# Edge counts and first projection in another order: two tiles turned and one projected ahead, the projection a block ahead of the counts

## Chip, core and metric

One core of a Trainium2 chip runs the whole program as one launch. The metric is the device time of an execution in microseconds; smaller is better. "Before" is the kernel as it stands, "after" the changed one.

## What is computed

A graph of 1250 nodes with 768 features and 20000 edges (sorted by destination) goes through two blocks, each of graph attention layers and a mixture of experts, with layer norms and residuals. The attention layer, cut to what matters here:

```python
def _gat_layer(x, W, attn_l, attn_r, bias, src, dst, num_heads, head_dim, use_elu):
    z = (x @ W).reshape(N, num_heads, head_dim)
    el = jnp.sum(z * attn_l, axis=-1)
    er = jnp.sum(z * attn_r, axis=-1)
    e = jax.nn.leaky_relu(el[src] + er[dst], NEG_SLOPE)
    m = jax.ops.segment_max(e, dst, num_segments=N)
    ex = jnp.exp(e - m[dst])
    denom = jax.ops.segment_sum(ex, dst, num_segments=N)
    alpha = ex / denom[dst]
    out = jax.ops.segment_sum(alpha[:, :, None] * z[src], dst, num_segments=N)
    out = out + z + bias.reshape(1, num_heads, head_dim)
    return jax.nn.elu(out) if use_elu else out
# layers 0 and 1: 12 heads of 64 columns; layer 2: one head of 768; layers 3 and 4: 4 heads of 512, one of 768
```

## The kernel before

The nodes are ten tiles (T) of 125 rows (P). Edges are not gathered: a dense matrix AT of edge counts (source tile, destination) and a bias matrix MB (a large negative number where there is no edge) are built once and used by all layers. A head then computes, for each of ten source tiles and each half of 625 destinations, an exponential over a dense 125 x 625 block, multiplies it by the counts (`weights`) and sums with TensorE (`sum_block`).

**Layer 0** builds the counts and projects in one stream of work. The prelude (`graph_begin`, `graph_begin_vector`, from L1018 and L1788) waits for five small inputs, counts the edges per destination tile on VectorE (the pass in L1798, eleven times), and works out a table of which groups of edges belong to which block. Then come ten blocks, b = 0 to 9. In a block VectorE makes one-hot matrices (`one_hots`, two comparisons per 125 edges, L1841 and L1842, four buffers), TensorE multiplies them into three banks (`graph_block`, opened in L1049, closed in L1057), ScalarE copies the block out, TensorE turns it in three pieces (`graph_turn`, L1066) and ScalarE stores the counts. After its comparisons VectorE normalizes tile b (`norm_a`, then ScalarE's square root `mid`, then `norm_b` with L1872), scores the projected tile b-3 (`score`, L1945 and L1949, twice each) and writes the bias row (`graph_bias`). TensorE's order between the close of a block and the next is: transposes of tile b-1 (L1095), the first half of the projection of tile b-2 (12 matmuls in L1106), turn 0, the second half, turns 1 and 2. Blocks 0 and 1 have no projection; tiles 8 and 9 are projected behind block 9. Behind that VectorE takes, for head 0, the maxima over the edges in three pieces (`max_part`, L2009: 4, 4 and 2 node tiles wide), each piece after `spread_el` (L1178) has spread the scores over the partitions with TensorE. The first rows of scores are spread by 20 tile columns (`spread_scores`, L1221), copied by ScalarE (L1602), the scores of all heads are turned (L1244), the exponent banks are opened (`open_blocks`, L1311), and head 0 begins; its first exponential is in L1671.

**Layer 1** has no counts to build: ten tiles are activated (L1909 to L1913), transposed, projected and scored in a loop, two tiles per round; then come the same maxima, spreads and openings. All maxima lie behind the loop: ten of the first piece, the score of tile 8, ten of the second, the score of tile 9, ten of the third.

**A head** in layers 0 and 1 is a sequence of 20 blocks j. VectorE computes the maxima of the next heads (L2038) and the weights (L2138). The sums of a half are divided in three steps at successive j (`finish_step`, L2146): L2153, L2158, then for the first half one product into a buffer (L2162), for the second half a sum of that buffer with z (L2165) and five fused operations, one per tile (L2168).

**Queues.** SyncE issues nearly all loads, in program order: the graph's five inputs, x tiles 0 and 1, two halves of the weights (L625), score vectors (L632). Each head's row of maxima is split into three parts by GpSimd (`part_rows`, L871) and goes through memory by SyncE (L692, L698). GpSimd also writes zeros to the expert output rows, seven transfers of 384 KB (L1001), ahead of everything.

The order of every engine is written out by hand; semaphores tie them.

## Time and profile before

| | |
|---|---|
| median of 3 runs | 2973.8 us (2970.6 to 2978.53) |
| profiled execution | 2971.53 us, its span 2969.9 us |
| TensorE matmul busy | 2693.4 us (91%) |
| weight loads | 1760.3 us (59%) |
| VectorE | 1778.6 us (60%) |
| ScalarE | 1144.1 us (39%) |
| GpSimd | 233.0 us (8%) |

The shares are means over stages with different limits, so a seam has to be read from its own rows. In the timeline a row gives the start, the duration (or, for merged instructions, the stretch that they cover) and, in brackets, how long the engine had been idle and what released it. The table of stretches gives for each stretch its length, then the busy time of matmuls, weight loads, VectorE, ScalarE and GpSimd with their instruction counts, the granted TensorE clock as a share of full speed, the mean share of the DMA engines and GB/s.

### The profile page before, as it was taken

Reading aid. Unit: us, or ns where it says so; the run is one execution under the profiler, and the core shown is the slowest. Engines: PE = TensorE matmul, PEld = TensorE weight load, DVE = VectorE, ACT = ScalarE, POOL = GpSimd, SP = SyncE. Lnnn points to the kernel's source line nnn. Section 1 sums busy time; section 2 is a strip of 40 time slices with the busy share of each in tenths; the row PEclk is TensorE's granted clock in tenths of the full one; section 3 lists DMA queues with packets and bytes.
Section 4 is the critical chain, followed back from the end, with each engine's and each line's share of the span. In section 5 each row is a group of like instructions: output and inputs, shape, how many; then the busy total and the mean of one; then the engine's idle time right before and its main releaser. Section 6 shows DMA issues by size and latency. Waiting matters only on the chain.

```text
span 2969.9 us, 38289 instructions
## 1 busy us (share of the span) xinstructions
PE 2693.4 (91%) x11765; PEld 1760.3 (59%) x11766; DVE 1778.6 (60%) x3595; ACT 1144.1 (39%) x1921; POOL 233.0 (8%) x316
## 2 busy tenths in 40 slices
PE   6998999999899998989689699789999899996996
PEld 4666555545555554656567344578887555565775
DVE  7887999966899996574411344686542334733111
ACT  1213999982499997220134111121111221201111
POOL 0000100100000100000011200000000000001332
PEclk9998999999999999999799899899999999997998
DMA  3000110010010101001355411112313110125655
GB/s 102 21 16 20 37 50 35 35 57 0 20 52 35 42 35 48 0 29 64 127 205 195 142 65 56 63 55 88 104 35 134 42 41 14 45 93 163 162 122 141
DMA packets 74212, 207.29 MB, mean 70 GB/s; under 512 B 11302, under 2 KB 24048, under 8 KB 71588
## 3 DMA queue, kind: packets, MB, share of 16 engines
q1 hardware_dynamic: 51189, 137.22, 12.8%
q0 software_dynamic: 15200, 49.29, 6.5%
q10 hardware_dynamic: 7700, 19.20, 1.8%
q8 instruction: 70, 1.15, 0.2%
q14 instruction: 53, 0.43, 0.0%
HBM read 153.93 MB, written 54.49 MB: 70 GB/s over the span
## 4 chain that ended last, share of the span: by engine, by line
PE 42%; DMA 6%; DVE 5%; issue 2%; ACT 1%; POOL 0%; ACTq 0%; SPq 0%; DVEq 0%; POOLq 0%
PE psum L1294 17%; PE psum L1106 11%; PE psum L1459 4%; PE psum L1468 4%; PE psum L1261 2%; DVE arena L1935 1%; DMA xn_rows<-arena 1%; DMA arena<-xn_rows,arena 1%; DVE arena L2125 1%; PE psum L1428 1%; PE psum L1394 1%; DMA arena<-y_rows,arena 1%; DMA arena<-raw 1%; PE psum L1095 0%; DMA arena<-in_L_w 0%
## 5 line engine op out<-in xcount | busy, mean ns | idle before, releaser
L1106 PE MATMUL psum<-arena 128*125 128x384 f32 (+1 forms) x1776 | 640.0, 518 | 4.4 <-ACT arena L1549 4.3
L1341 PE MATMUL psum<-arena 125*65 125x313 f32 (+1 forms) x1920 | 549.0, 426 | 1.6 <-DVE arena L2138 1.0
L1294 PE MATMUL psum<-arena 125*125 125x256 f32 (+3 forms) x2040 | 510.7, 411 | 4.8 <-DVE arena L2196 4.2
L1106 PEld LDWEIGHTS psum<-arena 128*125 128x125 f32 x1776 | 330.8, 189 | 282.6 <-issue 112.3
L1294 PEld LDWEIGHTS psum<-arena 125*125 125x125 f32 x2040 | 381.7, 188 | 123.7 <-DVE arena L2196 4.5
L2138 DVE SCALAR_TENSOR_TENSOR arena<-arena,edge_counts 125x625 f32<-125x625 f32 x480 | 378.9, 814 | 46.0 <-ACT arena L1671 46.0
L1341 PEld LDWEIGHTS psum<-arena 125*65 125x65 f32 x1920 | 260.5, 137 | 194.7 <-DVE arena L2138 10.2
L1671 ACT ACTIVATE arena<-psum,el 125x625 f32<-125x625 f32 x480 | 354.0, 780 | 52.9 <-PE psum L1327 19.9
L2038 DVE CUSTOM_DVE_ANT_0 arena<-arena,no_edge_bias 125x1250 bf16<-125x1250 f32 x250 | 365.1, 1460 | 12.8 <-ACT arena L1603 5.8
L1663 ACT ACTIVATE psum<-arena,el 125x625 f32<-125x625 f32 x480 | 357.2, 783 | 1.1 <-PE psum L1311 1.1
L1329 PE MATMUL psum<-row_parts,row_ones 128*125 128x313 bf16 (+1 forms) x920 | 211.0, 312 | 22.5 <-ACT psum L1663 8.9
L1935 DVE CUSTOM_DVE_ANT_0 arena<-arena 125x512 bf16<-125x512 f32 (+1 forms) x120 | 93.8, 782 | 192.7 <-ACT arena L1549 179.1
L1650 ACT ACTIVATE arena<-arena,el 125x625 f32<-125x625 f32 x120 | 97.5, 817 | 278.5 <-DVE arena L2125 278.4
L1459 PE MATMUL psum<-arena 128*128 128x128 f32 x1416 | 178.1, 287 | 13.8 <-issue 12.7
L1459 PEld LDWEIGHTS psum<-arena 128*128 128x128 f32 x1416 | 174.9, 202 | 23.2 <-issue 14.6
L1549 ACT ACTIVATE arena<-psum 125x384 f32 (+3 forms) x120 | 62.4, 524 | 315.6 <-PE psum L1106 311.6
L1329 PEld LDWEIGHTS psum<-row_parts,row_ones 128*125 128x125 bf16 x920 | 99.0, 135 | 140.2 <-ACT psum L1663 119.2
L1468 PE MATMUL psum<-arena 128*128 128x384 f32 x472 | 165.5, 498 | 14.6 <-ACT arena L1771 13.2
L2487 DVE TENSOR_TENSOR arena<-psum,arena 128x384 f32<-128x384 f32 x48 | 24.5, 553 | 194.7 <-POOLq L612 111.5
L1468 PEld LDWEIGHTS psum<-arena 128*128 128x128 f32 x472 | 87.2, 193 | 74.5 <-issue 25.3
L2180 DVE TENSOR_SCALAR small<-psum 125x1 f32<-125x1 f32 x60 | 9.3, 156 | 203.0 <-PE psum L1294 183.7
L1520 ACT ACTIVATE arena<-arena 125x768 f32<-125x768 f32 (+1 forms) x30 | 36.0, 1198 | 233.1 <-DVE arena L1880 155.7
(259 smaller groups left out, 2619.6 us busy)
## 6 DMA issues: line engine op xcount, KB each, us to landing
arena<-el_rows SPq DMA_DIRECT2D x45, 610.4 KB
arena<-in_L_ffn_W SPq DMA_DIRECT2D x16, 1152.0 KB, 8.6
arena<-in_L_w SPq DMA_DIRECT2D x16, 768.0 KB, 6.5
raw<-arena POOLq DMA_DIRECT2D x38, 250.0 KB, 3.1
y_rows<-arena SPq DMA_DIRECT2D x23, 384.0 KB, 2.6
arena<-raw SPq DMA_DIRECT2D x8, 1000.0 KB
arena<-in_x SPq DMA_DIRECT2D x20, 375.0 KB
xn_rows<-arena ACTq DMA_DIRECT2D x20, 375.0 KB
```

Of the source, the lines that this page charges most:

```text
L1106: ins = e.matmul(bank[0:P, 0:w], L.xt[u][:, k, :], L.w_sb[:, k, at:at + w], start=(k == 0), stop=(k == L.KT - 1))
L1294: ins = e.matmul(banks[2 + 2 * (j % 2) + c][0:P, 0:w], Ph[half][:, s, d * P:(d + 1) * P], (L.zh[u] if L.spill else L.z)[:, s, at:at + w], ...
L1329: ins = e.matmul(o[:, at:to], row_ones[:, :], row_parts[u][:, half * HALF + at:half * HALF + to], start=False, stop=True, skip_group_check ...
L1341: ins = e.matmul(o, L.z[:, s, h, :], Ph[half][:, s, at:to], start=(s == 0), stop=(s == T - 1))
L1459: ins = e.matmul(banks[6][:, ci * ST:(ci + 1) * ST], M.w1s[u][:, k, ci * 128:(ci + 1) * 128], M.xgt[:, k, :], start=(k == 0), stop=(k == C ...
L1468: ins = e.matmul(banks[2 + c][:, 0:C // 2], M.ht[:, ci, :], M.w2s[u][:, ci, c * (C // 2):(c + 1) * (C // 2)], start=(ci == 0), stop=(ci == ...
L1650: e.activation(L.e[j % 2], L.m[j % 2], ACT.Exp, bias=L.el2[:, s, bass.ds(h, 1)]).then_inc(L.e_ready, 1)
L1663: e.activation(block_exponents(j), L.erb[u][:, half * HALF:(half + 1) * HALF], ACT.Relu, bias=L.el8[:, s, bass.ds(h, 1)], scale=1.0 - SLOP ...
L1671: e.activation(L.ex[j % 4], block_exponents(j), ACT.Exp, bias=L.el2[:, s, bass.ds(h, 1)]).then_inc(L.e_ready, 1)
L1935: ins = e.tensor_tensor_reduce(L.sjunk[:, 0:L.D], zt, L.al_b[r][:, h, :], 1.0, 0.0, ALU.mult, ALU.add, L.elr[:, t, r * L.H + h:r * L.H + h ...
L2038: st.add(e.tensor_tensor_reduce(L.junk, L.elb[u], MB[:, t, :], 1.0, -3.0e38, ALU.add, ALU.max, mx[:, t:t + 1]))
L2138: e.scalar_tensor_tensor(out=Ph[half][:, s, :], in0=L.ex[j % 4], scalar=2.0, in1=counts, op0=ALU.min, op1=ALU.mult).then_inc(L.p_ready, 1)
```

## The change

Six things are changed together.

1. SyncE loads x tile 0 first, then the edge lists, identity and limits, node numbers, then x tile 1.
2. In the prelude VectorE normalizes tiles 0 and 1 between its counting passes, of which two become memsets; TensorE turns both tiles and projects tile 0 before the first block.
3. In block b TensorE projects tile b+1 and transposes tile b+2; the order is now first half of the projection, turn 0, transposes, second half, turns 1 and 2. VectorE normalizes tile b+2 and scores tile b in block b. Behind block 9 nothing is left to project.
4. The spreads of the first rows of scores are moved up, to before the last score, and split in two; in layer 1 nine of the ten maxima of the first piece move between the projections.
5. The second half of a head is finished with one product and one sum over both halves, in four steps instead of three.
6. GpSimd writes the zeros behind the row splits of layer 0.

```diff
         def graph_sync(e):
-            e.dma_start(ident[:, :], A["ident"]).then_inc(gs["in"], 16)
-            e.dma_start(iota, over(A["nodes"])).then_inc(gs["in"], 16)
-            e.dma_start(lim, A["group_limits"]).then_inc(gs["in"], 16)
             for j, name in enumerate(("dst", "src")):
                 e.dma_start(e_nat[j], A[name].rearrange("(j e) -> j e", j=GROUPS)).then_inc(gs["in"], 16)
+            e.dma_start(ident[:, :], A["ident"]).then_inc(gs["in"], 16)
+            e.dma_start(lim, A["group_limits"]).then_inc(gs["in"], 16)
+            e.dma_start(iota, over(A["nodes"])).then_inc(gs["in"], 16)
...
         def _(e):
+            load_first_tiles(e, layers[0], range(1))
             graph_sync(e)
-            load_first_tiles(e, layers[0], range(2))
+            load_first_tiles(e, layers[0], range(1, 2))
...
-            with e.Fori(MIN_TILES, MAX_TILES) as g:
-                e.dma_start(y_rows.rearrange("(g p) f -> p g f", p=ST)[:, g, :], A["no_outputs"]).then_inc(y_clear, 16)
...
-            for L in layers[0:3]:
+            gat_gpsimd(e, layers[0])
+            with e.Fori(MIN_TILES, MAX_TILES) as g:
+                e.dma_start(y_rows.rearrange("(g p) f -> p g f", p=ST)[:, g, :], A["no_outputs"]).then_inc(y_clear, 16)
+            for L in layers[1:3]:
                 gat_gpsimd(e, L)
...
-        def graph_begin(e):
+        def graph_begin(e, first_tiles, first_projection):
...
             ins.then_inc(gs["et_ready"], 1)
+            first_tiles()
             e.wait_ge(gs["ranges"], 1)
...
+            first_projection()
             e.wait_ge(gs["ranges"], 3)
...
+            def first_tiles():
+
+                transposes(0, 0)
+                transposes(1, 1)
+
+            def first_projection():
+
+                for c in range(2):
+                    e.wait_ge(L.w_in[c], L.since["w_in"][c] + L.totals["w_in"][c])
+                project(0, 0)
...
-                for b in range(T + 1):
-                    if b < T:
-                        graph_block(e, b, *told)
-                    if b >= 1:
+                for b in range(T):
+                    graph_block(e, b, *told)
+                    if b + 1 < T:
+                        project(b + 1, (b + 1) % 2, [0])
+                    graph_turn(e, b, 0)
+                    if b + 2 < T:
                         e.wait_ge(gs["at_sb"], 3 * b)
-                        transposes(b - 1, (b - 1) % 2)
-                    if b == 2:
-                        for c in range(2):
-                            e.wait_ge(L.w_in[c], L.since["w_in"][c] + L.totals["w_in"][c])
-                    if b >= 2:
-                        project(b - 2, b % 2, [0])
-                    if b < T:
-                        graph_turn(e, b, 0)
+                        transposes(b + 2, b % 2)
                     if b + 1 < T:
                         told = graph_span(e, b + 1)
-                    if b >= 2:
-                        project(b - 2, b % 2, [1])
-                    if b < T:
-                        if b >= 1:
-                            e.wait_ge(L.xt_ready, L.since["xt_ready"] + 2 + G * b)
-                        graph_turn(e, b, 1)
-                        graph_turn(e, b, 2)
+                        project(b + 1, (b + 1) % 2, [1])
                     if b == T - 1:
                         spread_el(range(0, 4))
-                spread_el(range(4, 8))
-                project(T - 1, 1)
+                        spread_el(range(4, 8))
+                    e.wait_ge(L.xt_ready, L.since["xt_ready"] + 2 + G * min(b + 3, T))
+                    graph_turn(e, b, 1)
+                    graph_turn(e, b, 2)
+                e.wait_ge(gs["at_sb"], 3 * T)
                 spread_el(range(8, T))
+                spread_scores()
+                spread_last_scores()
...
-            for b in range(T + 1):
+            st.add(e.memset(ge[:, 0:1], float(EP * PER)))
+            st.add(e.memset(ge[:, T:T + 1], 0.0))
+            for b in range(1, T):
+                if b in norm_steps:
+                    norm_steps[b]()
                 st.wait()
...
+                graph_begin_vector(e, st, {1: lambda: first_half(0), 4: lambda: second_half(0), 5: lambda: first_half(1),
+                                           8: lambda: second_half(1)})
...
                     one_hots(e, b, *told)
-                    e.wait_ge(L.x_in[u], L.since["x_in"][u] + 16 * (b // 2 + 1))
-                    norm_a(e, st, x, u, L.half_prep)
+                    if b + 2 < T:
+                        first_half(b + 2)
                     told, loads = [], graph_bounds(e, b + 1) if b + 1 < T else []
-                    if b == 3:
+                    if b == 0:
                         e.wait_ge(L.v_in, L.since["v_in"] + L.vectors)
-                    if b >= 3:
-                        score(b - 3, (b - 3) % 2, lambda r, told=told, loads=loads: told.append(loads[r]()) if loads else None)
-                    norm_b(e, st, x, x, u, L.mid, L.since["mid"] + b + 1, L.prepped)
+                    score(b, b % 2, lambda r, told=told, loads=loads: told.append(loads[r]()) if loads else None)
+                    if b + 2 < T:
+                        second_half(b + 2)
                     told += [load() for load in loads[len(told):]]
                     graph_bias(e, b)
-                score(T - 3, 1)
                 e.wait_ge(gs["bias"], T)
...
+                for t in range(4, T - 2):
+                    prep(t + 2, t % 2, t // 2 + 1)
+                    if t > 4:
+                        max_part(0, FIRST_PART[t])
+                    score(t, t % 2)
...
-                o = L.og[0][:, 0:HT * 64].rearrange("p (t f) -> p t f", t=HT)
-                if half == 0:
-                    e.tensor_tensor(o, sums[:, :, 0:64], rd.rearrange("p (t o) -> p t o", o=1).to_broadcast([P, HT, 64]),
-                                    ALU.mult).then_inc(L.out_done, 1)
+                if step == 2:
+                    e.tensor_tensor(L.scaled_sums[:, half * HT:(half + 1) * HT, :], sums[:, :, 0:64],
+                                    rd.rearrange("p (t o) -> p t o", o=1).to_broadcast([P, HT, 64]), ALU.mult).then_inc(L.out_done, 1)
                     return
-                st.add(e.tensor_tensor(L.z[:, 0:HT, h, 0:64], o, L.z[:, 0:HT, h, 0:64], ALU.add))
-                for d in range(HT):
-                    zh = L.z[:, half * HT + d, h, 0:64]
-                    ins = e.scalar_tensor_tensor(out=zh, in0=sums[:, d, 0:64], scalar=rd[:, d:d + 1], in1=zh, op0=ALU.mult, op1=ALU.add)
-                ins.then_inc(L.out_done, 1)
+                e.wait_ge(L.out_done, L.since["out_done"] + 2 + 2 * h + 2)
+                zh = L.z[:, :, h, 0:64]
+                st.add(e.tensor_tensor(zh, L.scaled_sums, zh, ALU.add))
```

## Rows read from the trace of the kernel before

**Rows 1.** Table of stretches in layer 0: us from:to, length, busy (instructions) per engine, clock, DMA
```profile
24.00:42.00 18.00, 15.05 (x67) 9.94 (x67) 13.43 (x41) 4.17 (x8) 0.00 (x0) 0.89 0.17 65
42.00:60.00 18.00, 15.72 (x79) 10.88 (x80) 15.46 (x48) 2.86 (x8) 0.00 (x0) 0.88 0.05 17
60.00:82.70 22.70, 22.70 (x108) 14.70 (x107) 17.52 (x54) 4.23 (x11) 0.00 (x0) 0.96 0.06 21
```

**Rows 2.** Timeline of the start: start us, us, engine, line, output, count, idle before
```profile
8.02 0.31 DVE L1790 MEMSET arena<- 125x300 uint32 x1 [7.87 <-DMA arena<-in_src]
...
17.43 0.23 PE L1027 MATMUL psum<-ident,arena 40*20 40x40 f32 x1 [6.49 <-DVE arena L1803]
...
23.97 1.30 PE L1049 MATMUL psum<-arena 125*125 125x418 bf16 x3 [5.84 <-issue]
...
35.54 0.28 PE L1057 MATMUL psum<-arena 125*125 125x1 bf16 x3
...
40.59 1.25 PE L1049 MATMUL psum<-arena 125*125 125x418 bf16 x3
```

**Rows 3.** Timeline from the last block's close to the first exponential
```profile
224.98 0.28 PE L1057 MATMUL psum<-arena 125*125 125x1 bf16 x3
...
263.93 0.17 DVE L2076 TENSOR_TENSOR small<-small 125x10 f32<-125x10 f32 x1
...
268.21 1.03 PE L1311 MATMUL psum<-row_ones 128*125 128x512 bf16 x4
...
274.51 1.46 ACT L1671 ACTIVATE arena<-psum,el 125x625 f32<-125x625 f32 x2
```

**Rows 4.** Table of stretches for one steady head
```profile
432.26:463.80 31.54, 30.38 (x131) 16.45 (x131) 31.09 (x54) 29.78 (x46) 3.65 (x4) 1.00 0.10 40
```

**Rows 5.** Timeline of one seam between two blocks, the close at 205.76
```profile
205.03 1.01 DVE L1859 BATCH_NORM_STATS2 small<-arena 125x6 f32<-125x384 f32 x2
...
205.76 0.28 PE L1057 MATMUL psum<-arena 125*125 125x1 bf16 x3
...
206.57 4.04 PE L1106 MATMUL psum<-arena 128*125 128x384 f32 x12
...
210.63 0.68 DVE L1872 TENSOR_SCALAR arena<-arena,small 125x768 f32<-125x768 f32 x1
...
215.41 0.70 PE L1049 MATMUL psum<-arena 125*125 125x418 bf16 x3
```

**Rows 6.** DMA issues by line, first 60 us: size, median us to landing
```profile
arena<-in_L_gnn_W SPq DMA_DIRECT2D x2, 1152.0 KB, 21.3
```

**Rows 7.** Timeline of the end of layer 1's projection
```profile
750.21 0.68 DVE L2009 CUSTOM_DVE_ANT_0 arena<-psum,no_edge_bias 125x500 bf16<-125x500 f32 x1 [0.34 <-DVE elr L1949]
...
753.37 0.49 ACT L1549 ACTIVATE arena<-psum 125x384 f32<-125x384 f32 x1 [3.38 <-PE psum L1106]
...
756.39 0.96 DVE L1945 TENSOR_TENSOR arena<-arena 125x768 f32<-125x768 f32 x1
...
775.26 0.17 DVE L2076 TENSOR_TENSOR small<-small 125x10 f32<-125x10 f32 x1
...
779.86 1.03 PE L1311 MATMUL psum<-row_ones 128*125 128x512 bf16 x4
...
783.58 0.78 ACT L1671 ACTIVATE arena<-psum,el 125x625 f32<-125x625 f32 x1 [0.92 <-PE psum L1327]
```

**Rows 8.** Timeline of a steady head, the finish of its second half
```profile
425.52 0.48 DVE L2165 TENSOR_TENSOR arena<-arena 125x320 f32 x1
...
425.93 1.04 DVE L2168 SCALAR_TENSOR_TENSOR arena<-psum,small,arena 125x64 f32 x5
```

**Rows 9.** Timeline, last row load of layer 0 and its first reader
```profile
622.91 0.23 SPq L698 DMA_DIRECT2D row_parts<-r_parts  x1
...
627.08 1.05 PE L1329 MATMUL psum<-row_parts,row_ones 128*125 128x313 bf16 x4
```

**Rows 10.** Table of stretches, a late projection with short waits of TensorE
```profile
1723.00:1746.00 23.00, 21.51 (x54) 9.51 (x54) 10.20 (x26) 3.77 (x8) 2.33 (x2) 1.00 0.27 85
```

More of the change, by code:

```diff
@@ L1172, in both, with spread, spread_scores, spread_last_scores @@
                     project(t, u)
+            def spread(column, t, bank, at):
+                return e.matmul(bank[0:P, at:at + P], L.elr[:, t, column:column + 1].to_broadcast([P, P]), ident[0:P, 0:P],
+                                start=True, stop=True)
+            def spread_scores():
+                e.wait_ge(L.z_ready, L.since["z_ready"] + RING + NC * T)
+                e.wait_ge(L.scored, L.since["scored"] + 2 + T - 1)
+                for t in range(8):
+                    spread(1, t, banks[t // 4], t % 4 * P)
+                for t in range(8):
+                    ins = spread(L.H, t, banks[2 + t // 4], t % 4 * P)
+                ins.then_inc(L.r_spread, 1)
+            def spread_last_scores():
+                for n, column in enumerate((1, L.H)):
+                    for t in (8, 9):
+                        ins = spread(column, t, banks[4], (2 * n + t - 8) * P)
+                ins.then_inc(L.r_spread, 1)
+                e.wait_ge(L.row1_sb, L.since["row1_sb"] + 1)
             def spread_el(tiles):
@@ L1203, in gat_tensor @@
             else:
-                with e.Fori(1 if L.late else 0, HT - 2) as i:
+                with e.Fori(1 if L.late else 0, HT - 3 if L.batched else HT - 2) as i:
                     for u in range(2):
                         both(2 * i + u, u, False)
+                if L.batched:
+                    both(4, 0, False)
+                    spread_el(range(0, 4))
+                    both(5, 1, False)
                 both(T - 4, 0, False)
-                spread_el(range(0, 4))
+                if not L.batched:
+                    spread_el(range(0, 4))
                 both(T - 3, 1, False)
@@ L1794, in graph_begin_vector @@
             e.wait_ge(gs["float"], 2)
-            for b in range(T + 1):
+            st.add(e.memset(ge[:, 0:1], float(EP * PER)))
[3 more added lines that the diff above has]
+                    norm_steps[b]()
                 st.wait()
@@ L2010, in max_part @@
                                                   ALU.add, ALU.max, part[g][:, t:t + 1]))
+            if not L.late and L is not layers[0]:
+                prep(0, 0, 0)
+                prep(1, 1, 0)
+            if L is layers[0]:
+                prepare_with_graph()
+            elif L.batched:
+                with e.Fori(0, HT - 3) as i:
+                    st.enter(i, 6 + (8 if L.prep == "ln" else 2))
+                    for u in range(2):
+                        prep(2 * i + 2 + u, u, i + 1)
+                        score(2 * i + u, u)
+                    st.leave(HT - 3)
+                for t in range(4, T - 2):
[3 more added lines that the diff above has]
+                    score(t, t % 2)
+            else:
+                for t in range(T - 2):
+                    prep(t + 2, t % 2, t // 2 + 1)
+                    score(t, t % 2)
             if not L.batched and L.inner is not None:
                 e.memset(L.z_ones, 1.0).then_inc(L.ones, 1)
-            max_part(0, range(T))
-            score(T - 2, 0)
+            max_part(0, FIRST_PART[T - 2] if L is layers[1] else range(T))
+            if L is not layers[0]:
+                score(T - 2, 0)
             max_part(1, range(T))
-            score(T - 1, 1)
+            if L is not layers[0]:
+                score(T - 1, 1)
             st.add(e.tensor_scalar(L.el2, L.elr[:, :, 0:L.H], SLOPE, None, ALU.mult))
@@ L2244, in batched_head @@
                     weights(h, j)
-                    if not first and 0 <= j - FINISH_AT_BLOCK < 3:
+                    if not first and 0 <= j - FINISH_AT_BLOCK < 4:
                         finish_step(h - 1, 1, j - FINISH_AT_BLOCK)
@@ L2302, in gat_vector @@
                     batched_head(L.H - 2 + u, u, L.H // 2 - 1, False, u == 0, False)
-                for step in range(3):
+                for step in range(4):
                     finish_step(L.H - 1, 1, step)
```

110 lines of the change are left out of this document (48 added, 62 removed).

## Prediction

> **What bounds the kernel now.** The change touches the first 1200 us of the span: layer 0 (edge counts, first projection, attention) and layer 1. I read the table of stretches first, then the timeline of each seam, because which engine ends a wait last differs from seam to seam.
>
> In layer 0 TensorE is the bound from about 60 us on: it is busy all of 60.0 to 82.7 us, while before that it stands idle for 2 to 3 of 18 us and is granted only 0.89 and 0.88 of its clock [rows 1]. Ahead of it lies a prelude that belongs to VectorE: it waits 7.87 us for the edge lists, counts edges in eleven passes (about 0.7 us each: 17.43 - 8.02 = 9.4 us, less some 1.6 for what stands around them), hands over the ranges at 17.43 us, and TensorE begins its first block at 23.97 us [rows 2]. Behind the blocks lies a tail: the last block closes at 224.98 us, the first weights' exponential runs at 274.51 us, 49.5 us later [rows 3]. In a steady head VectorE bounds: busy 31.09 of 31.54 us, ScalarE 29.78, TensorE 30.38 [rows 4].
>
> **Part 1: start of layer 0.** VectorE's prelude gains two normalizations. One costs 1.44 us for the first half (1.01 for the statistics at 205.03, some 0.4 for two small operations behind them) and 0.84 us for the second (a reciprocal of 0.16 and the 0.68 us of line 1872) [rows 5]; two are 4.6 us; their square roots run on ScalarE while VectorE counts. Two counting passes become memsets, minus 1.4 us, plus 0.2 for these [rows 2]. One tile of x (375 KB) now stands ahead of the edge lists, but 2.7 MB of zeroing leaves the queues; the lists took 7.87 us, I put the new wait at plus 0.4 us and keep minus 1 and plus 2.5 as bounds. Sum plus 3.8: ranges at 21.2 us.
>
> TensorE then projects tile 0 before the first block. It can start at 21.9 us, half a microsecond behind the ranges as now. Twelve matmuls take 3.9 us at the full clock (4.04 as shown) [rows 5], so 24 take 7.8 us, and 15.6 at half clock. TensorE has been idle before, so the first part is at half clock; I take 10 us. The weights landed 21.3 us after their issue, about 25 us, with the zeroing beside them [rows 6]; without it they should be there by 17, and if they were not, this adds up to 3 us. VectorE's table and the register loads (17.43 to 23.97 in the old order, 6.5 us [rows 2]) lie under the projection. The first block starts at 32.1 instead of 23.97 us, bounds 29.5 and 37.
>
> **Part 2: the blocks.** From 23.97 to 224.98 are 201.0 us. Between the close of a block and the start of the next, TensorE spends 5.05 us in blocks 0 and 1, which project nothing (35.54 to 40.59) [rows 2], and 9.65 us in the seven others (205.76 to 215.41) [rows 5]. That is 77.7 us; 123.3 us are the counts themselves. Of these the half clock in the first three stretches costs 18 x 0.11 + 18 x 0.12 + 22.7 x 0.04 = 5.0 us [rows 1]. With a projection in every early block there is no idle spell there: counts 118.3 us.
>
> What a seam costs in the new order is the point on which most hangs. Now the transposes of a tile stand first in the seam and their tile was normalized a whole block earlier. After the change half of the projection comes first, then turn 0, then the transposes of tile b+2, which VectorE normalizes in this same block: comparisons, first half, score of tile b (four operations of 0.96 us [rows 7]), second half. From the rows: VectorE ends the comparisons at 205.03; the normalized tile is finished at 210.63 + 0.68 = 211.31 us, 5.55 us behind the close at 205.76 [rows 5]. TensorE, without the 0.67 us of transposes in front (which end where the matmuls of 206.57 begin), would be through projection half and turn at 205.76 + 0.3 + 3.9 + 0.4 = 210.4 us. It waits 1.1 us, and with the restart the seam becomes 10.9 us instead of 9.65. This holds for b = 0 to 7; b = 8 has no transposes, 9.0 us. Together 8 x 10.9 + 9.0 = 96.2 us. The new last close: 32.1 + 118.3 + 96.2 = 246.6 us, 21.6 us later than now.
>
> **Part 3: tail of layer 0.** Tiles 8 and 9 are no longer projected behind the last block, and their scores no longer wait for that. VectorE: score of tile 9 to close + 3.3, bias row 0.8, twenty maxima of 500 columns at 0.6 us (ten and the step behind them lie between 750.21 and 756.39 [rows 7]), 0.5 for the scalings, ten of 250 columns, which I put at 0.34: the first maximum is ready at close + 21.0. It is ready now at 263.93 + 0.17 = close + 39.1 [rows 3]. Then the blocks for the exponents are opened. Now this waits until 268.21, 4.1 us, for 40 spread matmuls, their copies and the transposes of scores; in the new order these run under the maxima. From there to the first exponential stay the 6.3 us of 268.21 to 274.51, plus 0.5 because TensorE now comes out of a longer idle spell at half clock [rows 3]. Tail: 21.0 + 0.1 + 6.8 = 27.9 us instead of 49.5, minus 21.6. Layer 0 up to its first exponential: **plus 21.6 minus 21.6, zero**.
>
> **Part 4: finish of a head.** The second half's finish is a sum of 0.49 us and five fused operations, 1.04 us together: 425.52 to 426.97, 1.45 us [rows 8]. New are one product of 320 columns (0.49 us) and one sum of 640. A product of 768 columns takes 0.96 [rows 7], one of 320 takes 0.49, so 640 take 0.83. Pipelined 1.2 us: 0.25 saved, less some 0.05 for the waits of a fourth step: 0.2 us. VectorE is the bound in ten heads of each layer (in the last ones it has no more maxima to compute and ScalarE leads); TensorE and ScalarE leave 1.2 us of room per head. 20 x 0.2 = **minus 4.0 us**, bounds 0 and minus 5.
>
> **Part 5: layer 1.** Nine of the ten maxima of the first kind move forward between projections. VectorE gets 1.8 us more in each of three tiles where it has about 1 us of room; the activations behind them, and so the projection of tile 8, come some 2 us later. Now that projection's second half is copied at 753.37 + 0.49 = 753.9, and the score of tile 8 starts at 756.39, held by the ten maxima alone [rows 7]; 2 us later it would be copied at 756, so the score starts at 756 either way, and the 6 us of maxima are gained only to be waited for. What is gained lies behind: the first maximum is ready at 775.26 + 0.17 us, the opening waits until 779.86, 4.4 us, for spreads and transposes [rows 7] that now run before the last score. Against that, TensorE is then less busy and its next matmuls may run at half clock: from opening to exponential 3.7 us here [rows 7], 6.3 in layer 0 [rows 3], one table load of which is layer 0's own; I take 1 us. **Minus 3.4 us**, bounds minus 5 and 0.
>
> **Part 6: the zeroing moved.** GpSimd now issues its seven transfers of 384 KB behind the last row split of layer 0. SyncE's load of that row is issued at 622.91 us and its first reader runs at 627.08 [rows 9]; of these 4.2 us the load itself takes most. The Trainium skill says, in Trainium Kernel Development and Optimization (Key Constraints), that transfers of all queues share the same 16 engines and interleave; by that the small load is slowed, not barred. I take **plus 0.5 us**, bounds 0 and 4.
>
> **Sum.** 0 - 4.0 - 3.4 + 0.5 = -6.9 us. Against the profiled execution (2971.53 us, span 2969.9) that is 2964.6; the median of the runs is 2.3 us above it, so 2973.8 - 6.9 = **2966.9 us**.
>
> **Rivals.**
> *No wait in the seam.* If the normalized tile is ready when TensorE asks (a shorter score path, or a later close than I read), the seam stays at 9.65 us: 8 x 1.25 = 10 us less, 2956.9. Against it speaks that every duration in the chain is in the rows and that VectorE's order is fixed.
> *The clock falls in the seam: slower.* The mechanism has its place in the new wait of 1.1 us before each transposes. If it let the clock drop, the second half of the projection (3.9 us) would take 7.8: 8 x 3.9 = 31 us more, 2998. It decides from the first block in which the clock is lost there. For it speaks the 0.89 and 0.88 of the early blocks [rows 1], against it the stretch 1723 to 1746 us, 1.5 us idle in 23 and a clock of 1.00 [rows 10]. The Trainium skill describes this rule in TensorE: Matmul & The Clock Gate (A second HAM failure mode): frequent short idle spells between groups of matmuls can make the clock swing between its levels. The row of 1723 us does not show it.
> *The start is dearer.* Edge lists or weights land late, and the first projection runs at half clock throughout: first block at 36 us, 4 us more, 2971.
> *The edits do not do what they say.* ScalarE takes over in the heads and the cold clock eats layer 1: only -0.5 is left, near 2973.
>
> **Chances.** Forecast 0.50 (own range 2963 to 2971), no wait in the seam 0.22, dear start 0.14, no effect 0.08, clock 0.06. A measurement of this kernel tells about 0.3%, 8.9 us, from no change, that is below 2964.9 or above 2982.7. The rival without the wait and a third of the forecast lie below: faster 0.38. Slower is the clock and a little of the late start: 0.07. Range for 8 in 10: 2955 to 2976.
>
> **What would show it.** In the new trace: first block's matmuls near 32 us; seams of 10.9 us with TensorE waiting about 1.1 us for line 1872; clock 1.00 from the second block on; last close near 247 and first exponential near 274 us; head period 31.3 us; in layer 1 the opening right behind the first maximum. Wrong if the seams are 9.7 us, if the first block is beyond 35 us, or if the row load of 622.91 is late and its reader waits.

## The result, and the profile after

Before 2974.7 us (2968.7 to 2979.3, 15 runs), after 2982.8 us (2979.5 to 2987.9, 15 runs): ratio 1.0031, 95% interval 1.0023 to 1.0039. The change makes the kernel 8 us slower, at the edge of what a measurement tells; 2966.9 was forecast, with a range up to 2976. The profiled execution took 2987.7 us, 4.9 us above the median of its kernel, so rows below can be some microseconds worse than the usual run. Medians and ratios leave out two executions in the chip's slower state (3055.6 us of finish_later, 3570.4 us of the kernel before).

Busy time in the changed kernel:

```profile
span 2986.1 us, 38105 instructions
...
PE 2687.8 (90%) x11765; PEld 1754.9 (59%) x11766; DVE 1776.5 (59%) x3497; ACT 1145.3 (38%) x1921; POOL 239.1 (8%) x316
```

The timeline of the start, against [rows 2]:

```profile
11.96 0.31 DVE L1820 MEMSET arena<- 125x300 uint32 x1 [11.81 <-DMA arena<-in_nodes]
...
24.52 0.23 PE L1033 MATMUL psum<-ident,arena 40*20 40x40 f32 x1 [0.37 <-DVE arena L1837]
...
25.24 10.72 PE L1113 MATMUL psum<-arena 128*125 128x384 f32 x24
35.80 0.70 PE L1056 MATMUL psum<-arena 125*125 125x418 bf16 x3
```

VectorE waits 11.81 us for the inputs instead of 7.87. From there on the prelude is the forecast one: ranges 12.6 us behind its start (12.8 forecast), projection 10.7 us (10), first block right behind it, at 35.8 instead of 32.1.

One seam, against [rows 5], with VectorE's last step of the normalization, and TensorE's waits from 35 to 247 us (us in total, times, longest):

```profile
120.25 0.28 PE L1064 MATMUL psum<-arena 125*125 125x1 bf16 x3
120.39 4.12 PE L1113 MATMUL psum<-arena 128*125 128x384 f32 x12
124.34 0.60 PE L1073 MATMUL psum<-ident,arena 125*125 125x125 f32 x4
...
125.12 0.68 DVE L1906 TENSOR_SCALAR arena<-arena,small 125x768 f32<-125x768 f32 x1
...
125.90 0.83 PE L1102 MATMUL psum<-ident,arena 125*128 125x125 f32 x6 [0.96 <-ACT edge_counts L1526]
127.98 4.11 PE L1113 MATMUL psum<-arena 128*125 128x384 f32 x12 [1.26 <-ACT arena L1547]
131.93 0.82 PE L1073 MATMUL psum<-ident,arena 125*125 125x125 f32 x6
132.58 0.70 PE L1056 MATMUL psum<-arena 125*125 125x418 bf16 x3
```

```profile
PE psum L1113 <- ACT arena L1547: 10.2, 8, 1.4
PE psum L1102 <- ACT edge_counts L1526: 7.8, 8, 1.0
```

The forecast wait is there, eight times 0.97 us. It ends with the normalized tile (125.80), though the trace names ScalarE's copy, which had ended at 125.57. Behind the transposes stands a second one, eight times 1.27 us, which the forecast does not have: from 120.25 to 132.58 the seam takes 12.3 us, not 10.9. In two of the eight seams the clock fell as well: the table of stretches shows 0.87 for one, where the second half of the projection took 5.80 us instead of 4.11.

```profile
95.40:108.20 12.80, 10.60 (x38) 0.87 0.10 31
```

```profile
101.91 5.80 PE L1113 MATMUL psum<-arena 128*125 128x384 f32 x12 [1.24 <-ACT arena L1547]
```

Tail of layer 0 and end of layer 1's projection, against [rows 3, 7]:

```profile
265.25 0.28 PE L1064 MATMUL psum<-arena 125*125 125x1 bf16 x3
...
286.35 1.94 PE L1333 MATMUL psum<-row_ones 128*125 128x512 bf16 x4 [7.54 <-DVE small L2126]
...
293.55 1.57 ACT L1701 ACTIVATE arena<-psum,el 125x625 f32<-125x625 f32 x2
...
789.30 0.17 DVE L2126 TENSOR_TENSOR small<-small 125x10 f32<-125x10 f32 x1
...
789.61 1.05 PE L1333 MATMUL psum<-row_ones 128*125 128x512 bf16 x4 [1.74 <-DVE small L2126]
...
791.68 4.49 PE L1349 MATMUL psum<-ident,small 125*125 125x125 f32 x24 [0.91 <-ACT psum L1693]
```

The last close is 40.3 us later than before (21.6 forecast), the first exponential 19.0 us later (0). In layer 1 the opening now stands right behind the first maximum. The steady head, against [rows 4, 8] (a head and its DVE and POOL rows where the finish ends):

```profile
417.50:449.14 31.64, 30.22 (x131) 16.53 (x131) 31.20 (x51) 29.82 (x47) 3.87 (x4) 1.00 0.11 41
```

```profile
443.12 1.41 POOL L883 CAST arena<-arena 10x125 bf16<-10x125 f32 x1 [27.55 <-ACT arena L1669]
...
445.12 1.02 DVE L2216 TENSOR_TENSOR arena<-arena 125x640 f32 x1
446.07 0.89 DVE L2188 SCALAR_TENSOR_TENSOR arena<-arena,edge_counts 125x625 f32<-125x625 f32 x1
446.88 1.66 DVE L2088 CUSTOM_DVE_ANT_0 arena<-arena,no_edge_bias 125x1250 bf16<-125x1250 f32 x1
```

The period is 31.6 us as before (31.57 for 400.69 to 432.26), not 31.3. The new sum takes 1.02 us instead of 0.83, beside GpSimd's split of the row. So the heads give nothing: from the first copy of the sums to the last, layer 0 takes 353.6 us in both kernels. Against before, the copies of the sums lie 17.3 us later at both ends of layer 0, 13.0 to 13.2 in layer 1, and the span ends 16.2 us later.

### The profile page after: what moved, and what is told of

Read it like the earlier page. It is cut to its first block, busy times and chain, and to the rows that moved or that the text cites. A ratio compares the mean times of both kernels' runs of the same rounds, so it can differ in the third digit from the quotient of the medians.

```text
span 2986.1 us, 38105 instructions
## 1 busy us (share of the span) xinstructions
PE 2687.8 (90%) x11765; PEld 1754.9 (59%) x11766; DVE 1776.5 (59%) x3497; ACT 1145.3 (38%) x1921; POOL 239.1 (8%) x316
## 4 chain that ended last, share of the span: by engine, by line
PE 39%; DMA 7%; DVE 6%; issue 2%; ACT 1%; POOL 0%; DVEq 0%; SPq 0%; ACTq 0%; POOLq 0%
PE psum L1316 17%; PE psum L1113 11%; PE psum L1481 3%; PE psum L1490 3%; PE psum L1283 2%; DMA out_x<-arena 2%; DVE arena L1980 1%; DMA xn_rows<-arena 1%; DMA arena<-xn_rows,arena 1%; DVE arena L2175 1%; PE psum L1416 1%; DMA arena<-y_rows,arena 1%; PE psum L1450 1%; DMA arena<-raw 1%; DMA arena<-in_L_w 1%
## 5 line engine op out<-in xcount | busy, mean ns | idle before, releaser
L1701 ACT ACTIVATE arena<-psum,el 125x625 f32<-125x625 f32 x480 | 354.0, 780 | 54.6 <-PE psum L1349 21.2
L1693 ACT ACTIVATE psum<-arena,el 125x625 f32<-125x625 f32 x480 | 357.2, 783 | 11.6 <-PE psum L1333 11.6
```

Source lines behind the costliest of these rows:

```text
L1693: e.activation(block_exponents(j), L.erb[u][:, half * HALF:(half + 1) * HALF], ACT.Relu, bias=L.el8[:, s, bass.ds(h, 1)], scale=1.0 - SLOP ...
L1701: e.activation(L.ex[j % 4], block_exponents(j), ACT.Exp, bias=L.el2[:, s, bass.ds(h, 1)]).then_inc(L.e_ready, 1)
```

## The experiments

Medians in us, the ratio against the kernel before, timed beside them:

| kernel | median | ratio, 95% interval |
|---|---|---|
| changed | 2982.8 | 1.0031, 1.0023 to 1.0039 |
| span_first | 2969.5 | 0.9986, 0.9976 to 0.9995 |
| norm_early | 2958.1 | 0.9952, 0.9938 to 0.9965 |
| inputs_old | 2983.8 | 1.0038, 1.0024 to 1.0051 |
| finish_alone | 2973.2 | 0.9997, 0.9988 to 1.0006 |
| finish_later | 2990.3 | 1.0059, 1.0045 to 1.0072 |
| maxima_back | 2988.1 | 1.0054, 1.0041 to 1.0067 |
| zero_start | 2964.8 | 0.9976, 0.9964 to 0.9988 |
| split_start | 2961.4 | 0.9961, 0.9949 to 0.9974 |
| warm_open | 2955.6 | 0.9949, 0.9936 to 0.9961 |
| warm_joins | 2951.4 | 0.9922, 0.9908 to 0.9936 |
| best | 2954.0 | 0.9929, 0.9915 to 0.9943 |
| before_joins | 2967.6 | 0.9978, 0.9969 to 0.9987 |

**The second wait of the seam: span_first.**

```diff
                     graph_turn(e, b, 0)
+                    if b + 1 < T:
+                        told = graph_span(e, b + 1)
                     if b + 2 < T:
                         e.wait_ge(gs["at_sb"], 3 * b)
                         transposes(b + 2, b % 2)
                     if b + 1 < T:
-                        told = graph_span(e, b + 1)
                         project(b + 1, (b + 1) % 2, [1])
```

> The changed kernel with one move on TensorE: the three register loads of the next block's range stand ahead of the wait for the normalized tile and its transposes instead of behind them. Theory (the second gap of 1.24 us in each of 8 seams, ahead of the second half of the projection, is these loads, which nothing covers since the transposes were made to wait): that gap vanishes, the seam from a block's close to the next block's first matmul goes from 12.35 to about 11.1 us, 8 x 1.24 = 9.9 us less, some 2973 us against 2982.8 of the changed kernel. Rival (TensorE waits there for ScalarE's copy of the transposed tile, which the trace names as the releaser): the gap and 2983 us stay.

Measured 13.3 us less than the changed kernel. The first wait stays, the second is gone; the seam is 10.84 us (112.98 to 123.82):

```profile
118.63 0.83 PE L1102 MATMUL psum<-ident,arena 125*128 125x125 f32 x6 [0.95 <-ACT edge_counts L1527]
119.30 4.04 PE L1113 MATMUL psum<-arena 128*125 128x384 f32 x12
...
123.82 0.34 PE L1056 MATMUL psum<-arena 125*125 125x418 bf16 x1
```

So the second wait was the three register loads. The releaser that the trace names there, ScalarE's copy, was only the last event before it. The nine seams are 15.5 us shorter in this trace (95.9 for 111.4 us): 12.1 by the loads, 1.51 in each of eight, where the expectation had the gap of 1.24 alone, and the rest by the clock, which was 1.00 in all blocks of this run, where the changed kernel lost 3.3 us in two seams.

**Both waits of the seam: norm_early.**

```diff
-                    score(b, b % 2, lambda r, told=told, loads=loads: told.append(loads[r]()) if loads else None)
-                    if b + 2 < T:
-                        second_half(b + 2)
+                    def behind(r, b=b, told=told, loads=loads):
+                        if loads:
+                            told.append(loads[r]())
+                        if r == 0 and b + 2 < T:
+                            second_half(b + 2)
+                    score(b, b % 2, behind)
```

> The changed kernel with VectorE's second half of the normalization of tile b+2 moved from behind the four score operations to behind the first of them, where ScalarE's root is there (root at 121.99, product ends 121.92). Theory (TensorE's wait for the normalized tile opens both gaps of the seam, 0.97 and 1.24 us, and the clock falls only behind them): no gap in the 8 seams, seam 12.35 to about 10.1 us, 8 x 2.2 = 18 us less, and with the dips of the clock (two of 1.7 us in the profiled run) some 2962 to 2965 us; granted clock 1.00 in every block from 60 us on. Rival (the clock falls whatever the seam does, or VectorE's one-hot masks become late): less than 12 us gained.

Measured 24.7 us less than the changed kernel, 15.2 us less than the kernel before. The normalized tile is there 1.9 us before its transposes, the seam is 9.70 us (110.35 to 120.05), as before's 9.65, with no wait, and the clock is 1.00 over 46 to 241 us (0.98 in the changed kernel):

```profile
112.32 0.68 DVE L1906 TENSOR_SCALAR arena<-arena,small 125x768 f32<-125x768 f32 x1
```

```profile
114.88 0.80 PE L1102 MATMUL psum<-ident,arena 125*128 125x125 f32 x6
115.52 4.04 PE L1113 MATMUL psum<-arena 128*125 128x384 f32 x12
...
120.05 0.70 PE L1056 MATMUL psum<-arena 125*125 125x418 bf16 x3
```

The register loads stand where they stood in the changed kernel, and cost nothing: what exposes them is the blocked wait ahead of them. 8 x 2.65 us of seams are 21.2; most of the rest is clock.

The clock fell in exactly two of the eight seams in each of the four traced kernels that have both waits (the changed one, inputs_old, maxima_back, finish_later: seams of 14.0 to 14.2 us, not always the same two), and in none where the second wait or both are gone.

**The start: inputs_old and zero_start.** inputs_old issues ident, nodes, limits, dst and src first and then both tiles of x. zero_start is norm_early with the zeroing back at the head of GpSimd's program.

> The changed kernel with the five graph inputs issued ahead of both feature tiles, in the old order; the zeroing of the scratch rows stays late. Theory (the first tile of 375 KB ahead of them and the node numbers last cost 3.9 us of VectorE's start): VectorE's first operation at 8.0 to 8.5 instead of 11.96 us; the first tile lands behind them, near 10, so 0 to 1 us is waited for it; first block at 32 to 33 instead of 35.8 us, 2979 to 2980 us. Rival (the landing goes by the bytes in flight from all queues, W and the attention vectors too, and not by the order of the small inputs): first operation stays near 12 us and nothing is gained.

Measured: nothing gained. VectorE starts at 7.97 us and then waits for the tile:

```profile
7.97 0.31 DVE L1819 MEMSET arena<- 125x300 uint32 x1 [7.82 <-DMA arena<-in_src]
...
12.82 1.02 DVE L1892 BATCH_NORM_STATS2 small<-arena 125x6 f32<-125x384 f32 x2 [3.75 <-DMA arena<-in_x]
```

The first normalization begins at 12.82 instead of 13.05 us. The prelude needs the inputs and the tile within a microsecond of each other, about 900 KB, and in either order these are there at 12 to 12.6 us. The first block came 1.6 us earlier (34.2): the ranges by 0.7 (23.86 for 24.52), and the projection took 9.8 instead of 10.7 us. The last close is still 1.6 us earlier (263.64 for 265.25), as the seams cost the same 111.4 us; behind it the joins of the first head ran at half clock for longer (4.47, 4.52 and 4.49 us for 4.92, 4.35 and 2.88), and the first copy of the sums comes at 325.47 as in the changed kernel (325.40). The five runs spread over 8.6 us, so a gain of 1.6 would not be seen in their median.

> The norm_early kernel with the seven DMAs that zero the scratch rows back at the start, as in the kernel before. The prediction's step (moving them costs 0 to 4 us at the row load they stand ahead of) against what the trace of the changed kernel shows (no wait at that row load): if moving them cost nothing in the heads, the head offsets stay flat. At the start they add 2.75 MB beside W (21.3 us to landing with them, 16.8 without), so the first projection, which starts at 25.1 us and needs W whole, starts at 25.5 to 27 us or has its second half late: 0 to 2 us more, 2958 to 2960 us. Rival (they delay the tile of features too): first operations on VectorE later than 11.8 us, 2961 us or more.

```profile
17.86 0.31 DVE L1819 MEMSET arena<- 125x300 uint32 x1 [17.71 <-DMA arena<-in_nodes]
...
40.92 0.70 PE L1055 MATMUL psum<-arena 125*125 125x418 bf16 x3
```

The rival, and dearer than it had it: the inputs 6.1 us later than in norm_early (17.71 for 11.64), the first block 5.4, the end of layer 1 5.0, the median 6.7 us. The seven DMAs delay the inputs as soon as these stand behind a tile; in the kernel before they did not (7.87 us, zeroing and all). So moving the zeroing gains 5 to 7 us in the new order, where the prediction had it cost 0.5.

**The first projection split: split_start**, norm_early with project(0, 0, [0]) ahead of the ranges' transposes.

> The norm_early kernel with the first half of the first tile's projection put ahead of TensorE's two transposes of the ranges, where TensorE is idle from 24.15 and in parts from 19.3 us. Theory (W is there at about 21 us and the projection, 10 us in front of the first counts, is what starts them late, while VectorE's first masks are ready at 31.5): the ranges' transposes about 1.5 to 2.5 us later, table and masks with them, first block at 33 to 34 in place of 35.5 us, 1.5 to 3 us less, 2955 to 2957 us. Rival (W lands later than 22 us, so the half projection only pushes the ranges back by its own 5 us): first block at 36 us or later, no gain.

```profile
23.32 5.10 PE L1114 MATMUL psum<-arena 128*125 128x384 f32 x12
28.36 0.20 PE L1034 MATMUL psum<-ident,arena 40*20 40x40 f32 x1
...
34.86 0.74 PE L1057 MATMUL psum<-arena 125*125 125x418 bf16 x3 [1.71 <-issue]
```

It starts only at 23.32, behind the second tile's transposes, pushes the ranges back by 4 us, and the masks come at 35.07: the first close is at 46.36 instead of 45.11 us. The median is 3.3 us above norm_early. The half projection was no use in that place. Not all of the 3.3 us need be its doing: at the end of layer 0 the two traces are level again, and in layer 1 the opening's joins ran at half clock in this one (4.49, 4.52 and 3.93 us), which cost 4.4 us.

**The finish of a head: finish_alone and finish_later.** finish_alone is the kernel before with scaled_sums and the four steps; finish_later moves the 640-column sum from block 10 to 13.

> The kernel before with the finish step of a head alone changed (one sum of 640 columns in place of one of 320 and five fused ones of 64). The prediction expected 4.0 us of it. Theory now (the sum of 640 takes about 0.95 us of VectorE's time in place of the expected 0.75, against 1.37 of the two old ones less the 0.40 of the new scaling, and meets GpSimd's split of the row): head period 31.5 to 31.6 us as before, 2974 to 2975 us, within 1 us of the kernel before. The prediction's own value: head period 31.3 us, 2970 to 2971 us.

Measured 2973.2 beside 2973.3, the period of 401.02 to 432.57 is 31.55 us. The by-shape table of that head has the sum at its long duration:

```profile
L2168 DVE TENSOR_TENSOR arena<-arena 125x640 f32 x1 | 1.0, 1023 | 0.0
```

> The changed kernel with the 640-column sum of a head's finish moved from block 10 to block 13 of the next head, behind GpSimd's split of the row. Theory A (the sum and its neighbours on VectorE are slowed by GpSimd's four operations beside them: the sum takes 1.02 us, a mask product 0.88 in place of 0.81): the sum takes 0.83 to 0.95 us, the head period goes from 31.64 to about 31.4 us, 22 heads, 3 to 5 us less, 2978 to 2980 us. Theory B (the sum of 640 columns costs 0.95 us wherever it stands, as the 320-column one costs 0.48 twice over, so that there never was anything to gain): the sum keeps at least 0.93 us, the period stays within 0.07 us of 31.6 and the time within 1.5 us of 2982.8.

```profile
453.71 0.81 DVE L2216 TENSOR_TENSOR arena<-arena 125x640 f32 x1
```

```profile
421.30:453.20 31.90, 30.43 (x132) 16.31 (x131) 31.31 (x51) 29.92 (x47) 4.51 (x4) 1.00 0.11 40
```

Both theories miss. The sum alone takes 0.81 us, the 0.83 that the prediction worked out, so B is wrong. But the head becomes 0.3 us longer, not shorter, and the median lies 7.5 us above the changed kernel: the mask products beside GpSimd are slow (1.81 for two instead of 1.52), GpSimd's own work grows from 3.9 to 4.5 us, and 0.15 us of idle appears. In the kernel before the same pair stood there and was as slow:

```profile
428.26 1.81 DVE L2138 SCALAR_TENSOR_TENSOR arena<-arena,edge_counts 125x625 f32<-125x625 f32 x2
```

The toll of the overlap falls on whoever stands beside GpSimd. No run takes the split of the row away, so that GpSimd is the cause is read from the rows and not shown by an edit; why place 13 is dearer by that much is not settled.

**The maxima of layer 1: maxima_back**, FIRST_PART with all ten maxima at T - 2.

> The changed kernel with the nine early maxima of layer 1 put back behind the score of tile 7, all ten together; the earlier spreads of the scores stay. The prediction's step (the nine maxima bring nothing by themselves, as the score of tile 8 then waits for the projection, and the whole gain lies in the opening): the offset of layer 1's heads against layer 0's stays at -4 to -9 us, the total within 1 us of 2982.8. Rival (the score of tile 8 comes earlier by what the maxima took, 3 us of which reach the first maximum: 789.30 against 775.26 + 17.2): the first maximum 3 us later, about 2986 us.

```profile
792.11 0.17 DVE L2126 TENSOR_TENSOR small<-small 125x10 f32<-125x10 f32 x1
```

The first maximum is 2.8 us later (792.11 against 789.30; layer 0 ended 0.7 us later, so 2.1 belong to the maxima), and the median 5 us above the changed kernel. The prediction's "gained only to be waited for" is wrong at the first maximum. But the median's 5 us are not to be seen in this trace: its first joins of layer 1 took 2.85 us and not 4.49, and its first and last copies of the sums there come 0.5 us earlier than in the changed kernel's. Where the 5 us arise stays open.

**The clock in the openings: warm_open, warm_joins, before_joins.** Idle matmuls keep TensorE busy where it would wait:

```diff
                 e.wait_ge(L.row1_sb, L.since["row1_sb"] + 2)
+                for n in range(24 if L is layers[0] else 6):
+                    e.matmul(banks[4][0:P, :], row_ones[:, :], row_ones[:, 0:1].to_broadcast([128, 512]), start=True, stop=True)
                 e.wait_ge(L.r_first, L.since["r_first"] + 1)
```

warm_joins makes the 24 into 30 and puts 3, 6 and 6 more, into bank 2, ahead of `wait_ge(L.relued, ...)` for j = 0, 2, 4 of the first head.

> The norm_early kernel with idle matmuls (four-bank opening's own shape, into a bank that the opening overwrites) ahead of the wait for the first maximum: 24 in layer 0, 6 in layer 1. Theory (7.5 us without a matmul let TensorE fall to half clock, the opening then takes 1.94 in place of 1.05 us and the joins of the first blocks 4.5 to 5.3 in place of 2.9, and the clock comes back 3 to 15 us behind the first exponential): the opening takes about 1.05 us, first exponential 1.5 to 2.5 us earlier, the first sums copy of layer 0 at 298 to 301 in place of 303.3, total 3 to 6 us less than 2958.1. Rival (the filler itself runs at half clock and ends after the first maximum, or the clock falls in the waits of the first blocks all the same, where TensorE waits 1.63 us for ScalarE at each pair): within 1.5 us of 2958.1 or above it.

> The norm_early kernel with idle matmuls in the openings of both layers: 30 instead of 24 ahead of the wait for the first maximum in layer 0 (24 ended 2.2 us before it), 6 in layer 1, and 3, 6 and 6 ahead of the waits for ScalarE in front of the first three pairs of row joins. Theory (in layer 0 it is the clock alone that makes the way from the opening to the first sums copy 42.0 us, 38.9 with the 24 idle matmuls, against 34.6 in layer 1 at full clock): 35 to 37 us in layer 0, first sums copy near 296 us, total 2951 to 2954 us. Rival (the clock falls in the openings however full TensorE is): 38 to 42 us, total as with the 24 alone, 2955.6.

The same rows in norm_early, warm_open and warm_joins:

```profile
261.28 1.94 PE L1333 MATMUL psum<-row_ones 128*125 128x512 bf16 x4 [7.54 <-DVE small L2131]
...
264.24 5.29 PE L1349 MATMUL psum<-ident,small 125*125 125x125 f32 x24 [0.81 <-ACT psum L1693]
```

```profile
260.40 1.17 PE L1335 MATMUL psum<-row_ones 128*125 128x512 bf16 x4 [2.23 <-DVE small L2133]
...
262.59 5.37 PE L1351 MATMUL psum<-ident,small 125*125 125x125 f32 x24 [0.81 <-ACT psum L1695]
```

```profile
260.97 1.08 PE L1335 MATMUL psum<-row_ones 128*125 128x512 bf16 x4 [0.91 <-DVE small L2137]
...
262.98 2.88 PE L1355 MATMUL psum<-ident,small 125*125 125x125 f32 x24
```

With 24, which end 2.2 us before the maximum, the opening is fast (1.17 us for 1.94) and the first joins still run at 1.2 GHz (granted clock 0.50 from 262.5 to 268.0). With all of them the joins take 2.88 us, and from the opening to the first copy of the sums (at 296.21) are 35.2 us instead of 42.0. warm_open won 2.5 us in the median (3 to 6 expected), which five runs that spread over 5 us do not make certain; its first copy of the sums came 4.0 us earlier. warm_joins won 6.7 us, clear of the spread.

> The kernel before, with 3, 6 and 6 idle matmuls ahead of the waits for ScalarE in front of the first three pairs of row joins of layers 0 and 1, and nothing else. It tells what of the 22 us between the kernel before and warm_joins belongs to the idle matmuls and not to the change. Theory (the joins at half clock, 4.49, 4.52 and 4.44 us in layer 0 and one of 3.96 in layer 1 in place of 2.88, are a loss of the kernel before as well): from the opening to the first sums copy 34.6 to 36 us in both layers in place of 39.9 and 36.3, 5 to 7 us less, 2966.5 to 2968.5 us. Rival (in the kernel before TensorE is busy until the opening, so the clock would mostly hold by itself in other executions, or the idle matmuls only delay the joins): less than 2 us.

```profile
270.29 2.88 PE L1331 MATMUL psum<-ident,small 125*125 125x125 f32 x24 [0.16 <-ACT psum L1667]
...
275.44 2.88 PE L1331 MATMUL psum<-ident,small 125*125 125x125 f32 x24 [0.96 <-ACT psum L1667]
```

6.1 us less than the kernel before, as the theory has it: the loss was there before the change. The change with its seam mended is worth 15 to 16 us (2958.1 against 2973.3, 2951.4 against 2967.6).

**best**: warm_joins with the old input order and the old finish.

> The warm_joins kernel with the old order of the inputs (first block at 34.2 in place of 35.5 to 35.8 us when tried alone) and the old finish of a head (head period 31.57 in place of 31.64 us, GpSimd's row split at 3.1 in place of 3.9 us). Theory: 1.3 us at the start and 22 x 0.07 = 1.5 us in the heads, so 2.5 to 3 us less than warm_joins, 2949 to 2951 us. Rival (the start's gain is given back at the first seam, where the clock fell in that run, and 0.07 us of a head is no more than a shift between neighbours): within 1 us of warm_joins.

2.6 us slower, not 2.5 to 3 faster. The first block came at 35.1 us, 0.2 before warm_joins; the heads of layer 0 gained 0.2 us in all. At the end of layer 1 the two profiled runs are 0.2 us apart and their spans 3.1, so the difference arises behind it, where the programs are the same; why is open. Both edits are worth nothing that can be seen. **warm_joins, 2951.4 us, is the fastest kernel here**, 0.8% below the kernel before.

## Why the prediction was wrong

**Part 1** failed in the term "plus 0.4 us" for the inputs behind a tile, with 2.5 as its bound: it was 3.9. What lies behind it was right within 0.7 us a step. The first block came 3.7 us late: the rival "the start is dearer" (36 us) is what happened, by late inputs. The clock has at most the 0.7 us by which the projection was longer than forecast (10.7 for 10), and the weights no part: they landed near 21 us, not "by 17", but TensorE asked for them at 25.24.

**Part 2** failed as well, and it is the step that decides. Its first wait was right: 0.97 us for 1.1. But "with the restart the seam becomes 10.9 us" did not ask what stands *behind* the blocked transposes in TensorE's program. The three register loads had cost nothing where matmuls ran just ahead of them; behind the wait they open a gap of 1.27 us. Their price stood in before's trace, as a gap of TensorE in block 0, which projects nothing:

```profile
39.18 1.62 PE L1066 MATMUL psum<-ident,arena 125*125 125x125 f32 x6 [1.24 <-issue]
```

span_first gives the forecast seam (10.84), which shows that in an undisturbed seam this is all that was missed: 8 x 1.45 = 11.6 us.

The rival of the falling clock was half right. It came true in two of eight seams and cost 1.7 us each time, where the rival had 3.9 us in each of the eight; with the second wait gone, or both, the clock held in every block. The Trainium skill's rule in TensorE: Matmul & The Clock Gate (A second HAM failure mode), that short idle spells between groups of matmuls can make the clock swing, was set aside on the word of one stretch [rows 10]; the row of 95.40 us shows it. The rival "no wait in the seam" was what norm_early built: a wait removed by a move of one operation.

Together with part 1: 3.7 + 11.6 + 3.6 for the seams beyond 12.35 us (two dips of the clock, some tenths in others) less 0.3 in the counts are the 18.6 us by which the last close is late (265.25 for 246.6).

**Part 3** was right: 28.3 us from close to exponential, 27.9 forecast. Its "zero" for layer 0 fell because the last close came 18.6 us later than forecast.

**Part 4** failed. The duration of the sum (0.83) was right when it stands alone; it was priced without its neighbour on GpSimd, and VectorE is the bound there. The sum (1.02 for 0.81), the maximum behind it (1.66 for 1.45) and the mask products around them (0.88 and 0.89 for 0.81) are 0.57 us longer than alone; in the kernel before only one pair of mask products was, by 0.29. The 0.28 us between them are more than the 0.2 us gained. Minus 4.0 was 0, the upper bound. The rival "the edits do not do what they say" had this outcome, and the cold clock in layer 1 too, but through ScalarE, which did not take over (busy 29.82 of 31.64 us).

**Part 5** was right in size, -4.2 for -3.4, by luck: two errors offset each other. The first maximum does come forward (3.2 us in the profile; putting the maxima back returned 2.1 of them), and the cold clock takes more than the 1 us set aside: joins of 4.49 us for 2.85. Where it stayed warm (span_first, inputs_old, norm_early, zero_start) layer 1 brought 8.6 to 9.0 us. Such turns may also be behind the 8 us between the fastest and slowest run of the changed kernel; that was not tested.

**Part 6** was right at the row load (637.82, no wait at its reader, head offsets flat) and looked for the price in the wrong place: the move gains 5 to 7 us at the start.

Sum for the profiled execution: 18.6 + 0.4 at the first exponential, less 1.8, because the first head lost less to the clock than before's; then -4.2 in layer 1 and 0.1 in its heads; +13.2 at its end, where -6.9 was forecast, 20.1 us off. Behind layer 1, where nothing was changed, another 3.0 us come, which makes 23.1. In the medians it is 15.9, as the profiled execution of the changed kernel lies 4.9 us above its median and before's 2.3 us below the one that the forecast used.

## What to carry over

When a step is moved so that an engine blocks on it, list everything behind it in that engine's program up to the next long instruction, register loads too: all that was free behind running matmuls is now paid for. Price an edit on a bound engine with the neighbours it will meet. And look at gaps of 1 to 2 us on TensorE twice: for themselves, and for the matmuls behind them at half clock, which can cost nearly twice the gap again (0.91 us of wait ahead of layer 1's first joins in the changed kernel, then joins of 4.49 us for 2.85).

## What the runs showed of the hardware

- Three register loads on TensorE opened a gap of 1.24 to 1.27 us where TensorE had just been waiting, and none where matmuls ran ahead of them (norm_early). Taking them out from behind the wait shortened the seam by 1.51 us.
- GpSimd's first cast took 0.28 us (426.10) beside VectorE's fused operations with an input from PSUM (kernel before) and 1.41 us beside a maximum over two inputs from SBUF; VectorE's sum of 640 columns took 1.02 us beside it and 0.81 alone. The Trainium skill says, in GPSIMD Engine Reference (1. Specifications), that GpSimd shares its SBUF interface with VectorE, with contention from VectorE instructions that have two SBUF inputs; by that the old five fused operations were the ones that did not collide, and these rows agree.
- 375 KB ahead of 525 KB of small inputs delayed them by 3.9 us; with 2.75 MB of zeroing from GpSimd's queue beside them, by 9.8. The zeroing alone, in the kernel before, did not (7.87 us with it, 7.82 in inputs_old without).
- The same wait of 0.91 us ahead of the first joins of layer 1 was followed by joins largely at 1.2 GHz in the changed kernel (4.49 us, granted clock 0.63 from 791.6 to 796.2) and at 2.4 GHz in norm_early (2.85 us, 1.00). With idle matmuls in the waits they ran at 2.4 GHz (2.88 us) in both layers of warm_joins and before_joins. What decides without them stays open.
